# Second graph attention: the fourth row's sum made by VectorE instead of TensorE

## The edit

VectorE adds fd to all four rows, and the logit of row 3 is computed from SBUF as those of the others are. The function that made the sum of row 3 on TensorE, its calls ahead of the loop and in it, its signal and the two PSUM buffers are gone; TensorE waits for the rows of a group itself before it weighs them.

```diff
--- before.py
+++ after.py
@@ -1185,7 +1185,6 @@
 
         def attention_single(ahead):
 
-            BY_PE = S - 1
             with stage() as st:
                 b = slot_buffers(st, W)
                 row = b["row"]
@@ -1205,10 +1204,8 @@
                 share = [sb(f"share{u}", [P, S + 1, P], F32, st) for u in range(2)]
                 dsum = sb("dsum", [P, 1], F32, st)
                 pA = [pb(f"pA{u}", [P, 2, 512], F32, st) for u in range(2)]
-                pS = [pb(f"pS{u}", [P, 2, 512], F32, st) for u in range(2)]
                 att_in, dve_step, init_ok = sems(st, "att_in", "dve_step", "init_ok")
-                sum_ok = Signal(st, "sum_ok", BY_PE, U, U)
-                sum_pe = Signal(st, "sum_pe", 1, U, U)
+                sum_ok = Signal(st, "sum_ok", S, U, U)
                 logits = Signal(st, "logits", S, U, U)
                 lin_ok = Signal(st, "lin_ok", 1, U, U)
                 ex_in = Signal(st, "ex_in", 1, U, U)
@@ -1266,28 +1263,15 @@
 
                     @block.tensor
                     def _(pe):
-                        for s in (summed, total, sum_pe):
+                        for s in (summed, total):
                             s.open(pe)
                         pe.wait_ge(init_ok, 1)
 
-                        def add(i, off, tile):
-                            rows_wait(pe, b, i, off)
-                            logits.wait(pe, i, off - 2)
-                            for q, lo, up in HB:
-                                pe.matmul(pS[off % 2][:, q, 0:HALF], ident[:], row[off % U][:, BY_PE, lo:up],
-                                          start=True, stop=False)
-                                last = pe.matmul(pS[off % 2][:, q, 0:HALF], ident[:], of(fdt, tile)[:, lo:up],
-                                                 start=False, stop=True)
-                            last.then_inc(sum_pe.sem, 1)
-
-                        add(0, 0, 0)
-                        second, = sum_tiles(pe, 1, 1, 0)
-                        add(0, 1, second)
                         turns = pe.value_load(ctl[0:1, C_TURNS:C_TURNS + 1], min_val=1, max_val=MAX_TURNS)
                         with pe.Fori(0, turns) as i:
-                            t = sum_tiles(pe, 0, U + 2, i)
+                            t = sum_tiles(pe, 0, U, i)
                             for u in range(U):
-                                add(i, u + 2, t[u + 2])
+                                rows_wait(pe, b, i, u)
                                 shared.wait(pe, i, u)
                                 kept.wait(pe, i, u - 2)
                                 for j in range(S):
@@ -1322,7 +1306,7 @@
                         def dot(i, off, tile):
                             rows_wait(dve, b, i, off)
                             fd = of(fdt, tile)
-                            for j in range(BY_PE):
+                            for j in range(S):
                                 logits.wait(dve, i, off - 1, j + 1)
                                 dve.tensor_tensor(leak[:, j, :], row[off % U][:, j, 0:D], fd[:, 0:D], ALU.add)\
                                    .then_inc(sum_ok.sem, 1)
@@ -1330,15 +1314,9 @@
                             dve.tensor_tensor(lin[off % 2][:], row[off % U][:, :, D:W][:, :, 0],
                                               fd[:, D:D + 1].to_broadcast([P, S]), ALU.add).then_inc(lin_ok.sem, 1)
                             for j in range(S):
-                                if j < BY_PE:
-                                    sum_ok.wait(dve, i, off, j + 1)
-                                    ins = dict(out=leak[:, j, :], in0=leak[:, j, :], in1=attr[:])
-                                else:
-                                    logits.wait(dve, i, off - 1, j + 1)
-                                    sum_pe.wait(dve, i, off)
-                                    ins = dict(out=split(leak[:, j, :]), in0=halves(pS[off % 2]), in1=split(attr[:]))
-                                dve.scalar_tensor_tensor(scalar=0.0, op0=ALU.max, op1=ALU.mult, **ins,
-                                                         accum_out=dots[off % 2][:, j, :]).then_inc(logits.sem, 1)
+                                sum_ok.wait(dve, i, off, j + 1)
+                                dve.scalar_tensor_tensor(out=leak[:, j, :], in0=leak[:, j, :], in1=attr[:], scalar=0.0,
+                                                         op0=ALU.max, op1=ALU.mult, accum_out=dots[off % 2][:, j, :]).then_inc(logits.sem, 1)
 
                         def arguments(v, i, u, tile):
                             k = u % 2
```

## The program it belongs to

```python
def gatv2(x, src, dst, Ws, bs, Wd, bd, attn):        # second call: H = 1, D = 768
    H, D = attn.shape
    fs = (x @ Ws + bs).reshape(-1, H, D)
    fd = (x @ Wd + bd).reshape(-1, H, D)
    e = jax.nn.leaky_relu(fs[src] + fd[dst], 0.2)
    logits = jnp.einsum('ehd,hd->eh', e, attn)
    m = jax.ops.segment_max(logits, dst, num_segments=N)
    ex = jnp.exp(logits - m[dst])
    denom = jax.ops.segment_sum(ex, dst, num_segments=N)
    alpha = ex / denom[dst]
    out = jax.ops.segment_sum(alpha[:, :, None] * fs[src], dst, num_segments=N)
    return jax.nn.elu(out)
...
    h = gatv2(x, src, dst, W1s, b1s, W1d, b1d, attn1).reshape(N, DIM)
    h = layer_norm(h + x, ln1_w, ln1_b)
    out = gatv2(h, src, dst, Wos, bos, Wod, bod, attno).reshape(N, DIM)
    return layer_norm(out, lno_w, lno_b)
```

## The kernel as it stood

| | us |
|---|---|
| median of 3 runs | 3424.81 (3422.26 to 3427.84) |
| profiled execution | 3424.99 |
| its span | 3423.3 |
| TensorE busy | 2869.4 (84%) |
| VectorE busy | 2306.1 (67%) |
| ScalarE busy | 1693.3 (49%) |
| GpSimd busy | 1607.2 (47%) |

### Its profile

One profiled execution on the slowest core, in us unless ns is written; L12 is line 12 of the kernel. 1 busy time (PEld: TensorE's weight loads), 2 busy tenths in 40 slices (PEclk: granted clock), 3 DMA queues, 4 the chain that ended last, 5 costly groups with the idle time before them and its releaser, 6 DMA issues. The chain is left out here.

```text
span 3423.3 us, 59889 instructions
## 1 busy us (share of the span) xinstructions
PE 2869.4 (84%) x13554; PEld 2146.9 (63%) x13555; DVE 2306.1 (67%) x4378; ACT 1693.3 (49%) x5352; POOL 1607.2 (47%) x2067
## 2 busy tenths in 40 slices
PE   0396798889879799999676999999999995777799
PEld 0253455445445455555245999999999983555598
DVE  5234799999967688888475555555555547888743
ACT  0010799999932122333243656666566566777400
POOL 2473666566536555555112445544444445555201
PEclk6698899999989899999788999999999997989899
DMA  1332544444431355556226677777777746666411
GB/s 36 108 93 78 180 131 125 123 137 124 126 125 47 107 166 170 170 174 186 85 79 213 231 238 241 244 239 242 239 239 234 231 156 212 204 200 204 137 33 64
DMA packets 174949, 545.50 MB, mean 159 GB/s; under 512 B 55331, under 2 KB 56343, under 8 KB 174723
## 3 DMA queue, kind: packets, MB, share of 16 engines
q0 software_dynamic: 82000, 370.33, 34.5%
q1 hardware_dynamic: 72596, 128.39, 12.1%
q10 hardware_dynamic: 20304, 46.21, 4.3%
HBM read 461.31 MB, written 83.81 MB: 159 GB/s over the span
## 5 line engine op out<-in xcount | busy, mean ns | idle before, releaser
L2160 PE MATMUL pO<-wh,gT 128*128 128x384 f32 x3264 | 865.7, 339 | 22.9 <-ACT gT L2111 19.6
L770 POOL DMA_INDIRECT row<-fs_d,rec x400 | 463.3, 1158 | 392.1 <-PE pA L1295 167.8
L2160 PEld LDWEIGHTS pO<-wh,gT 128*128 128x128 f32 x3264 | 593.5, 188 | 32.1 <-ACT gT L2111 27.6
L2160 PE MATMUL pO<-wl,gT 128*128 128x384 f32 x1632 | 546.7, 335 | 0.0
L2174 DVE TENSOR_SCALAR cntge<-pT 128x768 int32<-128x768 int32 x137 | 131.2, 958 | 426.7 <-PE pT L485 234.0
L1003 ACT ACTIVATE sj<-sj 128x96 f32<-128x96 f32 x1176 | 313.2, 268 | 87.1 <-DVE sj L1120 85.9
L2111 ACT ACTIVATE gT<-cntge 128x256 fp32r<-128x256 f32 x822 | 295.3, 411 | 30.2 <-DVE cntge L2177 4.0
L2160 PEld LDWEIGHTS pO<-wl,gT 128*128 128x128 f32 x1632 | 307.7, 189 | 0.0
L770 POOL DMA_INDIRECT row<-y_d,rec x200 | 202.9, 1015 | 176.1 <-PE pR L2306 119.2
L2306 PE MATMUL pR<-row,share 128*128 128x384 f32 x384 | 169.5, 594 | 118.1 <-DVE acc L2354 65.8
L1042 PE MATMUL pS<-row,ident 128*128 128x384 f32 x400 | 179.2, 531 | 104.5 <-DVE sj L1120 64.3
(11 more groups left out here) (380 smaller groups left out, 5981.9 us busy)
## 6 DMA issues: line engine op xcount, KB each, us to landing
fdt<-in_L_gnn_W_rel_dram SPq DMA_DIRECT2D x170, 384.0 KB
startrow<-seen_d ACTq DMA_DIRECT2D x141, 320.0 KB
raw<-in_L_gnn_W_rel_dram SPq DMA_DIRECT2D x34, 384.0 KB
row<-fs_d,rec POOLq DMA_INDIRECT x400
kept_d<-fdt SPq DMA_DIRECT2D x10, 384.0 KB
kept<-kept_d SPq DMA_DIRECT2D x10, 384.0 KB
fs_d<-of SPq DMA_DIRECT2D x9, 388.0 KB
fd_d<-of SPq DMA_DIRECT2D x9, 388.0 KB
```

Source lines behind the costliest of these rows:

```text
L770: pool.indirect_dma_start(b["row"][u][:, j, :].bitcast(words), None, table, bass.IndirectOffsetOnAxis(ap=b["rec"][u][:, 2 * j + field:2 * ...
L2160: last = pe.matmul(pO[:, q, 0:HALF], gT[:, c, half, :].bitcast(F32R), w[:, c, lo:up].bitcast(F32R), start=c == 0 and k == 0, stop=c == KC ...
```

## Measured

Slower: a run takes 1.0% more time than it did.

| | before | after |
|---|---|---|
| median, us | 3423.53 (4 runs, 3420.76 to 3427.84) | 3460.43 (4 runs, 3453.53 to 3461.78) |
| ratio | | 1.0103, 95% interval 1.0085 to 1.012 |
| span of the profiled execution, us | 3423.3 | 3458.1 |

A forecast was written before the change was run, and what follows sets the result against it. The prediction took VectorE to set the pace of the second attention stage, with TensorE nearly full too. It summed 3424.8 + 43 (fourth add) - 12 (end of the stage) = 3456 us, range 3447 to 3467.

The forecast's parts named there:

- VectorE sets the pace: Second attention stage, 49 groups of 9.23 us: VectorE's instructions stand back to back, none of its gaps ends on TensorE.
- TensorE was not the pace: Second attention stage: the change takes 8 of 28 matmuls a group from TensorE, busy 173.85 of 180 us but not pacing.
- The add's price, +43 us: VectorE's fourth add in each group of the second attention stage: 0.87 us more, times 49 groups, +43 us.
- The end of the stage, -12 us: Without the unused group's sums, the last weighted sums follow the shares; stage ends about 2 us after VectorE, -12 us.
- The stated way to be faster: If VectorE's 61 us idle in the stage were waits for TensorE, the adds would fit: 3395 us; chance of faster 0.02.

## Afterwards

### Why the prediction was right, and where its terms were off

The main cause is shown: the fourth add on VectorE, 0.88 to 0.91 us in each step of a group in the undisturbed turns, 40.7 us in the stage, of which 10.2 us came back at its end. The prediction had 3456 us (range 3447 to 3467) and slower at 0.95; measured were 3460.43 us, 1.0% over before. That the sum came so close is in part luck: the add was taken 2.3 us too dear and the end 1.8 us too good, and the two misses nearly cancel.

What ended VectorE's idle time in the stage before the change, 1200 to 1600 us (total us, times, longest), its largest items; no line of this view names TensorE:

```profile
DVE lg L1348 <- issue: 14.1, 11, 1.3
DVE cntge L1366 <- DVE ge L1363: 10.3, 42, 0.3
DVE den L1374 <- DVE dsum L1372: 6.1, 40, 0.2
DVE top L1356 <- DVE ex L1353: 6.1, 39, 0.2
```

- **"VectorE sets the pace": it held.** The prediction read it from VectorE's gaps, none of which ended on TensorE, and not from the busy shares, of which TensorE's was the higher (174 against 156 of 180 us). Taking TensorE's eight matmuls away with no add put on VectorE left the turn of four groups at 37.4 us, and making four adds while TensorE kept those matmuls gave 40.65 us, as much as the changed kernel's 40.58. The work of TensorE changed neither.
- **"TensorE was not the pace" hid how near it was.** In the kernel before, with one of VectorE's three adds taken away, the turn fell to 33.9 us while VectorE ran ahead and soon came back to 37.2 us and more, with TensorE busy in 178.5 of 180 us, and the kernel gained 0.13%, an interval that reaches zero. TensorE's own pace, while it was busy without a break there, was 35.9 to 36.3 us a turn, against VectorE's 37.0 before the change; later it waited for rows whose gathers waited for its buffers. So the two stood within 3%: a fourth add on VectorE costs its full length, a third one taken away gives nearly nothing. The Trainium skill (Perfetto Trace Analysis, "Identifying the Most-Contended Engine") advises judging TensorE's headroom by the kernel's matmul flops against the peak and by the busy share of weight loads, as busy matmuls mislead. The flops were not worked out here. The weight loads were busy in 99.5 of 180 us, 55%, which taken alone looks like room, but with one add less on VectorE hardly any was found, and the weight loads stood at only 58% (19.71 of 33.90 us) while TensorE was busy without a break: for them the measurement decides, and the 97% of the matmuls was the better sign in this loop of 384-column float32 matmuls.
- **The add's price, +43 us, measured +40.7.** The length per add was right: (2.69 - 0.95) / 2 = 0.87 us predicted, a span of 3.56 against 2.69 us measured. The Trainium skill (VectorE: DVE Perf Modes, "Mode 1× (REGULAR) — the baseline") gives one float32 result a cycle whatever memory the operands are in; at its 0.96 GHz 768 columns would be 0.80 us, an estimate that lies just under the measured 0.87, and the dot took 0.95 us from PSUM as from SBUF, which agrees. The term was too large because the turns before were not all at VectorE's own 37.01 us: the first took 38.65, as VectorE stood idle once for 1.42 us ahead of its adds with nothing in the trace to name as releaser, and five around the middle and later took 37.12 to 37.42. In each of these five, one to three of the four-column subtractions took 0.32 to 0.34 us instead of 0.23. After the change all turns but the first took 40.56 to 40.62 us. The steady turn grew by 3.56 us, 0.89 us a group; over all 47 steps from one group to the next it is 0.84.
- **The end of the stage, -12 us, measured -10.2.** The mechanism held, but for the clock. In the kernel before, TensorE made sums of a group that nobody uses, whose rows landed late, ahead of its last weighted sums. With the add on VectorE but those sums kept, the stretch from the last comparison of keys to the last copy took 16.3 us, against 21.9 before and 12.5 after, so leaving the sums out gave 3.8 us, net of the slower weighted sums told below, and 5.6 came with the fourth add alone, 4.6 of them by the rows' earlier landing. The prediction had the weighted sums before the change at a slow clock. That was misread: the unneeded sums ran at 1.2 GHz (granted clock 0.50, 1631 to 1636.5 us) and the 16 weighted sums behind them at 2.4 GHz, in 5.44 us (0.98, 1636.5 to 1642 us). Without the unneeded sums the slow clock fell on the weighted ones: TensorE had stood idle 3.05 us for its shares before them, the granted clock was 0.50 from 1664 to 1668 us, and the 16 took 8.35 us. So the stage ended 3.9 us after VectorE's last work and not 2. In a kernel with one more add on VectorE, where the same 16 ran at 2.4 GHz, they took 5.43 us and the stage ended 0.1 us after it.
- **The rest of the program** wasn't in the sum. It took 5.8 us longer after the change in the profiled executions. This is no effect of the change that could be shown: the same stretch took 1790.1 us with four adds and TensorE's sums kept, 1778.8 with three adds and no sum of row 3, 1783.8 with two adds and TensorE's sums, and 1780.6 with five adds (1777.3 before, 1783.1 after), in no order that follows TensorE's load in the stage.
- **The stated way to be faster**, VectorE's 61 us of idle time being waits for TensorE, didn't happen: with three, four and five adds VectorE is idle in 24.3, 23.1 and 20.8 of 180 us. The largest part of it stands ahead of the first operation of the arguments, 14.1, 14.1 and 13.1 us in 400 us, and before the change it comes as eleven gaps of up to 1.3 us, one a turn, in the step that holds the loop's branch.

### What to carry to other kernels

When two engines are both nearly full, ask for each which of its gaps ends on the other; the one with no such gap sets the pace, and moving work onto it costs that work's full length. The other can still stand only a few per cent below, so a change the other way is no gain until it is known where the second engine's own pace lies: a kernel with the work left out shows it. Work that an engine does ahead for a group that never comes can hold back the end of a stage; its price is read from the last copy, not from the loop.

### What was not expected of the hardware

- With 8 of 28 matmuls of each group removed, TensorE waited for its shares (98 us in 400) and its granted clock in the stage was 0.87 instead of 1.00; with the 8 kept and four adds it was 0.98. The turn was the same, 40.58 and 40.65 us; the lower clock cost about 3 us, at the end of the stage.
- The step of a group that holds the loop's branch is longer than the others by 1.3 to 1.6 us on VectorE in every one of these kernels but the one with an add less, where TensorE and the rows hold VectorE back (10.29 against 8.96, 8.90 and 8.95 us before). With five adds, and with the sum of row 3 left out, it grew by about 0.2 us more than the others; a four-column subtraction took 0.43 and 0.45 us there where it took 0.23 elsewhere. Its cause stays open.
